# First heads stacked on the chip, opening work inside the first quads, and token lists by bf16 products

**Profiler page.** How to read it: one execution, slowest core, us unless ns; L and a number is a source line. 1 busy time by engine, 2 the same in 40 slices (tenths; PEclk the granted TensorE clock), 3 DMA queues, 4 the chain that set the end, 5 groups by cost and what they waited for, 6 DMA issues and landing times.

```text
span 639.5 us, 13429 instructions
## 1 busy us (share of the span) xinstructions
PE 599.7 (94%) x4071; PEld 526.0 (82%) x4081; DVE 447.4 (70%) x1151; ACT 350.9 (55%) x1120; POOL 312.5 (49%) x397
## 2 busy tenths in 40 slices
PE   7788888999898999999999999997999999999997
PEld 4677766799777999999999999996888888778775
DVE  4696788878857777777777877777599785444424
ACT  2567887643466756665657566664552264443320
POOL 7888886301634333333333333326102777777740
PEclk9799999999999999999999999999899999999999
DMA  5998940040000202010020202050570723323328
GB/s 163 221 156 223 159 55 2 1 155 2 1 1 1 68 2 66 0 42 24 1 64 0 66 0 66 0 166 12 131 207 18 210 86 107 101 99 104 105 74 321
DMA packets 27985, 52.36 MB, mean 82 GB/s; under 512 B 4235, under 2 KB 16011, under 8 KB 27851
## 3 DMA queue, kind: packets, MB, share of 16 engines
q1 hardware_dynamic: 22371, 38.79, 23.3%
q0 software_dynamic: 4512, 12.33, 6.0%
q10 hardware_dynamic: 1056, 0.66, 0.8%
HBM read 39.31 MB, written 12.45 MB: 81 GB/s over the span
## 4 chain that ended last, share of the span: by engine, by line
PE 67%; POOL 9%; DVE 8%; DMA 7%; issue 4%; ACT 3%; SPq 1%; another core or an unknown queue 1%; ACTq 0%; POOLq 0%; DVEq 0%
PE bank L228 45%; PE bank L1134 3%; PE bank L1671 3%; DMA yb<-hx,dst 3%; POOL yb L1486 2%; PE bank L1219 2%; PE bank L1126 2%; DMA hx<-yb 2%; POOL p L620 2%; PE bank L499 2%; PE bank L1599 2%; POOL xg L1481 1%; DMA Gf<-in 1%; DMA x<-in 1%; PE bank L515 1%
## 5 line engine op out<-in xcount | busy, mean ns | idle before, releaser
L273 POOL TENSOR_TENSOR p_sb<-p_sb,prec 128x256 f32<-128x256 f32 (+1 forms) x128 | 62.2, 507 | 165.7 <-DVE prec L267 165.7
L610 ACT ACTIVATE p<-bank,nmax 128x256 f32<-128x256 f32 (+1 forms) x128 | 52.6, 426 | 20.1 <-DVE nmax L602 19.5
L620 POOL TENSOR_TENSOR p<-p,rec 128x512 f32<-128x512 f32 x48 | 50.1, 1053 | 16.6 <-DVE rec L615 16.3
L1486 POOL DMA_INDIRECT yb<-hx,dst x47 | 47.9, 1019 | 18.5 <-issue 12.5
L228 PE MATMUL bank<-hTh,w3h 128*128 128x512 f32 x128 | 52.8, 413 | 1.9 <-DVE hTl L222 1.9
L228 PE MATMUL bank<-hTh,w3l 128*128 128x512 f32 x128 | 50.5, 394 | 0.0
L228 PE MATMUL bank<-hTl,w3h 128*128 128x512 f32 x128 | 50.0, 391 | 0.0
L228 PE MATMUL bank<-G,xTh 128*128 x188 | 49.9, 347 | 0.0
L1671 PE MATMUL bank<-wd,hx 88*128 x188 | 48.9, 383 | 0.0
L1539 ACT ACTIVATE hx<-bank 128x256 f32<-128x256 f32 x47 | 18.1, 385 | 55.2 <-DMA yb<-hx,dst 45.1
L260 ACT ACTIVATE p_sb<-bank,nmax 128x256 f32<-128x256 f32 x64 | 30.5, 476 | 28.2 <-DVE nmax L253 28.2
(11 more groups left out here) (262 smaller groups left out, 2080.1 us busy)
## 6 DMA issues: line engine op xcount, KB each, us to landing
Gf<-in SPq DMA_DIRECT2D x16, 352.0 KB, 5.3
qk<-staged SPq DMA_DIRECT2D x36, 128.0 KB, 6.1
staged<-qk SPq DMA_DIRECT2D x8, 512.0 KB, 8.4
w<-in SPq DMA_DIRECT2D x16, 256.0 KB, 3.0
wd<-in SPq DMA_DIRECT2D x1, 2816.0 KB
wv<-in SPq DMA_DIRECT2D x9, 256.0 KB, 3.5
wo<-in SPq DMA_DIRECT2D x9, 256.0 KB, 2.7
hx<-yb SPq DMA_DIRECT2D x2, 1024.0 KB, 10.2
```

The source lines that it names most:

```text
L273: pool.tensor_tensor(p, p, r.to_broadcast(p.shape), ALU.mult).then_inc(u.pn, 1)
L610: act.activation(job.probs(n % 2)[:, k, :], job.scores()[:, k, :], ACT.Exp, bias=nmax1[:, n % 2, i:i + 1], accum_out=sums1[:, n % 2, i:i + ...
L620: pool.tensor_tensor(p, p, rec1[:, n % 2, job.stats].unsqueeze(2).to_broadcast(p.shape), ALU.mult)\
L1486: pool.indirect_dma_start(yb[:, :], bass.IndirectOffsetOnAxis(ap=dst[:, s:s + 1], axis=0), ysb[:, s % 4, :], None)\
```

**Starting point.**

- time, median of 3 runs: 643.22 us (642.04 to 643.36)
- the profiled execution: time, span: 641.3 us, 639.5 us
- busy PE, DVE, ACT, POOL: 94%, 70%, 55%, 49% of the span
- granted TensorE clock, mean: 0.989
- chain that ended last, by engine: PE 67%, POOL 9%, DVE 8%, DMA 7%, issue 4%, ACT 3%

**Task.**

```python
x = x + attn(layernorm(x), Wq, bq, Wk, bk, Wv, bv, Wo, bo)      # 16 heads of 16
x = x + xattn(layernorm(x), token_ids, ctx, ctx, ctx)           # 4 experts by token id
x = x + ffn(layernorm(x), ...)                                  # below

# in ffn: causal attention of 16 heads of 128, then
logits = x2 @ gate_w.T                                          # 1024 tokens, 16 experts
top_w, top_i = top_k(softmax(logits), 4)
gu = einsum('th,eih->tei', x2, w1); act = silu(g) * u           # 176 inner columns
routed = sum over the four chosen experts of weight * (act @ w2[e].T)
return hid + routed + shared(x2)
```

**Change tried.** In the opening, quad 0 and 1 of batch 0 (chunk 0) no longer go through DRAM: VectorE builds selection matrices, 16 products on TensorE put the rows of the two parts in their stacked places in PSUM, and ScalarE and VectorE copy them out. All that concerns batches 1 to 3, the values of batch 0 and POOL's clearing moves into the jobs of the first quads (`pe_open`, `act_open`, `dve_open`, `pool_open`). In the lists, rows and slots are bf16 tiles with the tile index t innermost, against index tiles that POOL builds; the value is cut into a multiple of 64 and a rest, which makes 94 columns of 47, added up at the end.

```diff
-        F_JOBS = {1: ("qk", 2, 0), 2: ("qk", 2, 1), 3: ("v", 2), 4: ("qk", 3, 0), 5: ("qk", 3, 1), 6: ("wo", 0),
-                  7: ("v", 3), 10: ("wo", 1), 13: ("turn", 0), 14: ("wo", 2), 15: ("turn", 1)}
+        F_JOBS = {2: ("qk", 2, 0), 3: ("qk", 2, 1), 4: ("v", 2), 5: ("qk", 3, 0), 6: ("wo", 0), 7: ("qk", 3, 1),
+                  8: ("v", 3), 10: ("wo", 1), 13: ("turn", 0), 14: ("wo", 2), 15: ("turn", 1)}
...
+        def pe_stack0(pe):
+            pe.wait_ge(s_castc, 4)
+            pe.wait_ge(s_q4, 2)
+            for ps, x, pair in ((S1[0], 0, 0), (S1[1], 1, 0), (S1[2], 0, 1), (F1, 1, 1)):
+                for i in range(2):
+                    m = 2 * pair + i
+                    for r in range(2):
+                        mm = pe.matmul(ps[:, i * T:(i + 1) * T], sel_part(x, r)[:, m * P:(m + 1) * P], qk4[:, 0, 2 * x + r, :],
+                                       start=(r == 0), stop=(r == 1), skip_group_check=True)
+                mm.then_inc(s_tk, 4)
...
+        def act_stack0(act):
+            act.wait_ge(s_kz, PIECES - 2)
+            for pair in range(2):
+                act.wait_ge(s_tk, 4 + 8 * pair)
+                act.activation(qk1[0][:, 0, 2 * pair:2 * pair + 2, :], two(S1[2 * pair][:, :]), ACT.Copy).then_inc(s_qs[0], 24)
+            act.wait_ge(s_tk, 16)
+            for g in range(QUADS):
+                rows = slice(g * (P // QUADS), (g + 1) * (P // QUADS))
+                act.activation(qk1[0][rows, 1 + g, 2:4, :], two(F1[rows, :]), ACT.Copy).then_inc(s_qs[0], 24)
+
+        def dve_stack0(dve):
+            dve.wait_ge(s_kz, PIECES - 2)
+            dve.wait_ge(s_tk, 8)
+            for g in range(QUADS):
+                rows = slice(g * (P // QUADS), (g + 1) * (P // QUADS))
+                dve.tensor_copy(qk1[0][rows, 1 + g, 0:2, :], two(S1[1][rows, :])).then_inc(s_ks[0][g], 48)
...
-            if job is JC and n < B:
-                pool_bo1(pool, n)
+            if job is JC and 2 <= n < B + 2:
+                pool_bo1(pool, n - 2)
...
+        def pe_open(pe, k):
+            if 1 <= k < B:
+                pe_turn1(pe, k)
+            if k == 2:
+                pe.wait_ge(n1.hT, 2)
+                pe.wait_ge(s_qs[0], 96)
+                pe_qk1(pe, 1, 0)
+            elif k == 4:
+                pe_qk1(pe, 1, 1)
+            elif k == 5:
+                pe.wait_ge(s_w1[2], 16)
+                pe_v1(pe, 0)
+            elif k == 6:
+                pe.wait_ge(s_qe1, 6)
+                pe_v1(pe, 1)
...
+        def dve_open(dve, k):
+            if k < B - 1:
+                dve_apply1(dve, k + 1)
+            elif k in (4, 6):
+                dve_split1(dve, 1, k // 2 - 2)
+
+        def pool_open(pool, k):
+            if k in (1, 8, 9):
+                for t in {1: (2, 3), 8: (4, 5), 9: (6, 7)}[k]:
+                    pool_vzero(pool, t)
+            elif 2 <= k < 8:
+                pool_zero1(pool, 1, range(2 * k - 4, 2 * k - 2))
+            elif k == 10:
+                pool.memset(gate[:, :, :], 0.0).then_inc(s_init, 1)
...
+        def pool_index(pool):
+            pool.wait_ge(u3.o, 4 * H3)
+            pool.wait_ge(s_lb, DONE + 32)
+            pool.tensor_copy(rows16, cst[:, C_ROW:C_ROW + P].unsqueeze(2).to_broadcast([P, P, NT])).then_inc(s_ix, 1)
+            pool.tensor_copy(slots16, cst[:, C_SLOT:C_SLOT + SLOTS].unsqueeze(2).to_broadcast([P, SLOTS, NT])).then_inc(s_ix, 1)
...
         def pe_list(pe, k):
-            pe.wait_ge(s_rt, RT_POS + 3 * k + 3)
+            pe.wait_ge(s_rt, RT_POS + 4 * k + 4)
             for t in range(NT):
-                mm = pe.matmul(LS_PS[:, 0:SLOTS], Rk[k][:, t, :], Vk[k][:, t, :], start=(k == 0 and t == 0),
+                mm = pe.matmul(LS_PS[:, 0:2 * SLOTS], Rk[k][:, :, t], Vk[k][:, :, :, t].rearrange("p i s -> p (i s)"), start=(k == 0 and t == 0),
                                stop=(k == TOPK - 1 and t == NT - 1), skip_group_check=True)
...
@@ the order on POOL before the jobs @@
-            for b in range(1, B):
-                pool_stats1(pool, b)
-            for t in range(NT):
-                pool.memset(vb1[:, t, :], 0.0).then_inc(s_vz, 1)
-            pool_zero1(pool, 1)
-            pool.memset(gate[:, :, :], 0.0).then_inc(s_init, 1)
+            pool_stats1(pool, 1)
+            pool_stats1(pool, 2)
+            pool.wait_ge(s_q4, 2)
+            split1(pool, 0, 1)
+            pool_stats1(pool, 3)
+            for t in range(2):
+                pool_vzero(pool, t)
@@ the order on TensorE before the jobs @@
             pe_qk1(pe, 0, 0)
             pe_qk1(pe, 0, 1)
-            pe_turn1(pe, 1)
...
-            pe_v1(pe, 1)
-            pe.wait_ge(s_castc, 2)
-            pe.wait_ge(n1.hT, B)
+            pe_stack0(pe)
+            pe.wait_ge(s_castc, 6)
             for k in range(3 * NQ):
                 pe_job(pe, k)
+                pe_open(pe, k)
```

More of the change, by code:

```diff
@@ L60 @@
 RT_MASK = 9 + 2 * NT
-RT_POS = RT_MASK + 11 + NT
-RT_ESL = RT_POS + 3 * TOPK + 4
-RT_TOK = RT_ESL + 3
+RT_POS = RT_MASK + 14 + NT
+RT_ESL = RT_POS + 4 * TOPK + 4
+RT_TOK = RT_ESL + 4
 def decoder_kernel(nc, x_in, tok_in, ctxT_in, wqT_in, wkT_in, wvT_in, woT_in, vec_in, bo_in, ffn_qk_in, ffn_v_in, ffn_o_in,
@@ L337, in decoder_kernel @@
         S1, PT1, O1, F1 = bank[0:3], bank[3:5], bank[5:7], bank[7]
+        sel = ctxTl[:, :, :, :].rearrange("p e q n -> p (e q n)")
+        s_tk = s_st[0][0]
         class Job:
@@ L427, in pe_v1 @@
         def pe_v1(pe, b):
-            ps = O1[0] if b < 2 else F1
-            if b == 1:
-                pe.wait_ge(s_ve1, 2)
+            ps = O1[0] if b < 1 else F1
             for t in range(2):
@@ L475, in pe_s1 @@
             load, times = stack_home(b, c)
-            pe.wait_ge(s_qs[load], 96 * times)
             pe.wait_ge(s_ks[load][g], 48 * times)
+            if n == 0:
+                pe.wait_ge(s_qs[load], 24 if job is JA else 72)
+                if job is JB:
+                    pe.wait_ge(s_ks[load][1], 48)
+            else:
+                pe.wait_ge(s_qs[load], 96 * times)
             if n:
@@ L578, in sp_stack @@
             if b == 1:
-                sp.wait_ge(s_kz, 2 * PIECES)
+                sp.wait_ge(s_kz, 2 * PIECES - 2)
             elif b >= 2:
@@ L583, in sp_stack, with sel_part, dve_select, two @@
             stack(sp, b, range(CH), range(QUADS), range(QUADS))
+        def sel_part(x, r):
+            return sel[:, (2 * x + r) * HQ * P:(2 * x + r + 1) * HQ * P]
+        def dve_select(dve):
+            dve.wait_ge(s_init, 4)
+            heads = ident[:, :].rearrange("p (h d) -> p h d", d=HD1)
+            for x in range(2):
+                for r in range(2):
+                    dst = sel_part(x, r).rearrange("p (h a e d) -> p h a e d", a=2, e=2, d=HD1)
+                    if r:
+                        dve.tensor_copy(dst[:, :, x, 1 - x, :], heads).then_inc(s_castc, 1)
+                    else:
+                        dst = dst[:, :, 0, :, :] if x else dst[:, :, :, 0, :]
+                        dve.tensor_copy(dst, heads.unsqueeze(2).to_broadcast([P, HC, 2, HD1])).then_inc(s_castc, 1)
+        def pe_stack0(pe):
[4 more added lines that the diff above has]
+                    m = 2 * pair + i
+                    for r in range(2):
+                        mm = pe.matmul(ps[:, i * T:(i + 1) * T], sel_part(x, r)[:, m * P:(m + 1) * P], qk4[:, 0, 2 * x + r, :],
+                                       start=(r == 0), stop=(r == 1), skip_group_check=True)
+                mm.then_inc(s_tk, 4)
+        def two(a):
+            return a.rearrange("p (m n) -> p m n", m=2)
+        def act_stack0(act):
[13 more added lines that the diff above has]
+                dve.tensor_copy(qk1[0][rows, 1 + g, 0:2, :], two(S1[1][rows, :])).then_inc(s_ks[0][g], 48)
         def pool_zero1(pool, i, pieces=range(PIECES)):
@@ L591, in act_v1 @@
             act.wait_ge(s_v1, b + 1)
-            act.wait_ge(s_vz, NT)
-            ps = O1[0] if b < 2 else F1
+            act.wait_ge(s_vz, 2 * (b + 1))
+            ps = O1[0] if b < 1 else F1
             for t in range(2):
@@ L690, in dve_aux1 @@
                 dve_apply2(dve, done[1])
-            if n < 3 and job is not JA and n:
-                for step in ((0, 1), (2,), (3,), (4, 5))[2 * n - 2 + (job is JC)]:
+            if n in (3, 4) and job is not JA:
+                for step in ((0, 1), (2,), (3,), (4, 5))[2 * n - 6 + (job is JC)]:
                     dve_onehot(dve, step)
@@ L734, in pool_job, with act_open, pool_vzero @@
             pool_later(pool, n, job)
+        def pe_open(pe, k):
[13 more added lines that the diff above has]
+                pe_v1(pe, 1)
+        def act_open(act, k):
+            if 1 <= k < B:
+                act_hT1(act, k)
+            if k == 3:
+                act_qk1(act, 1, 0)
+            elif k == 5:
+                act_qk1(act, 1, 1)
+                act_v1(act, 0)
+            elif k == 6:
+                act_v1(act, 1)
+        def dve_open(dve, k):
```

(88 more changed lines are left out.)

**Effect.** Slower: a run takes 0.81% more time than it did.

The changed kernel takes 647.09 us (median of 10 runs, 644.75 to 650.99) beside 642.39 us for the kernel before in the same runs: ratio 1.0081, 95% interval 1.0055 to 1.0108. It is slower by about 5 us. The profiled execution took 647.83 us with a span of 646.0 us.

A forecast was written before the change was run, and what follows sets the result against it. It took the DRAM path to bound the opening, busy POOL and PE the first quads, and PE's products the lists. From 643.2 it took 4.5 for the opening and 4 for the lists: 634.7 us, between 629 and 640.

The forecast's parts named there:

- First scores near 15.3, 9.8 us earlier: Opening, batch 0: after VectorE's split near 13 and selection products to 15, first scores start near 15.3 instead of 25.11.
- 3 to 6 of these 9.8 us stay: First attention: work moved into the first quads takes much of the opening's 9.8 us back; 3 to 6 left, say 4.5.
- The list products fall from 7.0 to 2.5 us: Lists on PE: bf16 with one pass instead of two, but 94 columns for 47, takes 2.5 us, 4.5 less.
- The expert slots shift with the lists, 4 us: After the lists: gathers wait for the lists, so the expert slots shift whole, counted as 4 us.
- The strongest way to slower, late stacks, 646 us: Quads 2 and 4 stall for late stacks beyond the opening's gain, lists gain nothing: 646 us; slower had chance 0.07.
- 18 transfers ahead of the first scores: Opening before the change: 18 transfers back from DRAM lie between batch 0's rows leaving PSUM and the first scores.

**Why the prediction was wrong.**

The forecast was 634.7 us, 8.5 us faster, and 647.1 was measured, outside the range of 629 to 640.

- *First scores near 15.3, 9.8 us earlier*: nearly right, 16.18 and 8.9 us. With the opening part of the change alone they came at 15.37, and that kernel lost as much.
- *3 to 6 of these 9.8 us stay*: this step failed. It priced the work moved into the first quads (groups of four heads) at 3.8 to 6.8 us, 5.3 in the sum. The first attention's quads, from the first score product to the last job's, take 103.3 us in place of 87.7. The 15.6 us more eat the 8.9 and leave a lag of 6.7 us.

**The main cause is the work that was moved into the quads of the first attention.** Before, it ran ahead of them, side by side with the transfers; inside, it takes the turns of engines that the quads already use, and it brings waits. With the opening part of the change alone the kernel has a ratio of 1.0077 to the kernel before; with the list part alone 0.9992. And with the stacking on the chip but the preparation left in front, the quads take 87.3 us again.

The error of thought shows in TensorE's busy times. The sum counted some 9 us of products that move (8.4 were: 15.30 us of work ahead of the first score before, 9.05 after, 2.1 of these new), but charged only 5.3 us for all that moves, as if part of it went into gaps of the quads. None did. From the first score product to that of quad 9, TensorE is busy 45.4 us before and 55.1 after, 9.7 more, and idle 6.2 before and 12.4 after, 6.2 more, of which 4.8 are one wait. Counted with the preparation, from 4.0 us to quad 9, it is busy 60.7 us before and 64.2 after, and idle 12.0 before and 15.5 after: both grew. Of the work, 2.1 us are the 16 new selection products. As long as the products take what they take, no order of this work could have won more than the 12.0 us of idle time less these 2.1, and the change made the idle time longer. I never made that sum, nor that of POOL, which had most of its clearing and the bias additions to fit between normalisations.

The 15.6 us more by place, as the profiled execution has them: 6.8 in quads 0 to 3 (TensorE busy 5.0 longer, idle 1.8 longer); 4.9 waiting ahead of quad 4; 2.1 in quads 4 and 5, at a granted clock of 0.79; 2.0 in quads 6 to 8, where a fill of 1.7 us came to quad 8; from quad 9 on 0.3 less. What undoing them showed:

- The 4.9 us of waiting had two limits, each hiding the other: batch 1's rows landed at 50.3, and with them out of the way POOL's normalisation of quad 3 was done only at 49.6. With the transfers of batch 1 cut in two, so that the first half starts early, the time did not move (1.0088); with POOL's additions and clearings put later alone it got worse (1.0142); with both it was 1.0075, within the interval of the changed kernel (1.0055 to 1.0108).
- With the value products of batch 3 also moved from quad 8 to quad 12 the ratio was 1.0030 (1.0005 to 1.0054). Most of what that execution gained lies in quads that this last move does not touch, so its worth is likely and not shown.
- With VectorE's token masks, which the change had taken from quads 1 and 2 to 3 and 4, moved on to quads 11 and 12, quad 9 came 1.6 us ahead of the kernel before, but quads 12 and 13 took 15.5 us in place of 10.9, and the ratio was 1.0110.

So no one wait is the loss, and no run with the work inside the quads was as fast as the kernel before. In the changed kernel TensorE is busy 82%, POOL 79% and VectorE 70% of the time from the first score to quad 9, in quads 6 to 8 POOL even 93%. What was put into later quads made those longer: the value products quads 12 and 13 from 10.9 to 12.0 us, the masks on top of them to 15.5.

- *The granted clock* was in no term of the sum. In the kernel before it was 0.50 (the lower of its two levels, 1.2 of 2.4 GHz) from 25.1 to 31 us, right after TensorE had stood still for 2.9 us, which the change removed (1.00 from 15 to 45); in the changed kernel TensorE stood still for 4.8 us ahead of quad 4, and the clock was 0.69 from 51 to 60, against 1.00 there before. From 4.0 us to quad 9 its mean is 0.95 before and 0.96 after: the low stretch changed its place and is not the loss.
- *The list products fall from 7.0 to 2.5 us*: mis-sized; they take 5.7, and only 0.7 of the 1.3 us saved lie on the chain. A product of 94 columns lying 16 bytes apart takes 0.18 us in the row. With the columns side by side eight products take 0.70 us and not 1.54, but then VectorE's two products a list take 1.9 to 2.2 us each in place of 0.34, and the kernel was slower (1.0125). The Trainium skill, page "SBUF — State Buffer", section "Door 1: The DMA port swizzle", says that SBUF is read in lines of 16 bytes and that an access which crosses to a new line pays a penalty; the trace agrees in direction, by these 0.70 and 1.54 us.
- *The expert slots shift with the lists, 4 us*: failed. The first gather gained 0.5 us against the start of its stretch. VectorE does the residual, the slots' expert numbers and the token numbers in this order (3.4 us from the first to the last), and the residual waits for a shared product that stands on TensorE behind two of the four lists. The other two ran beside it. In the kernel before they had ended at 489.88, and VectorE came to the token numbers at 490.03, so shortening them had nothing to give. The list part alone was within 0.4% of the kernel before (0.9967 to 1.0016).
- *The strongest way to slower, late stacks, 646 us*: this came true in part. Batch 1's rows came late, released at 39.06 in place of 34.07, and quad 4 waited 4.9 us, but quad 2 did not wait for its transfers, the wait was less than the 8.9 us gained, and with it removed the time stayed. That 646 lies so near to 647.1 is in part luck. I gave slower a chance of 0.07.
- *18 transfers ahead of the first scores*: misread, though no term used it. In the kernel before 12 transfers carry the half of batch 0 that the first scores need, 6 issued by SyncE and 6 by ScalarE; SyncE's other 12 carry the second half.

What stays open: which of the moved pieces cost the 6.8 us in quads 0 to 3; executions of like kernels differ there by 2.7 us (29.2 to 31.9), with a granted clock of 1.00 in the shorter and 0.95 in the longer one. Why POOL's later additions and clearings alone made the kernel slower was not settled. Neither was whether the stacking on the chip by itself would gain: with it alone the ratio was 1.0046, but there one operation of VectorE took 9.6 us beside POOL's clearing and held the first scores back to 30.77.

**What to carry to other kernels.**

Before work is moved from a preparation into a loop, add up each engine's busy and idle time over preparation and loop together: the start comes earlier by all the work that is moved, the end only by idle time of the busiest engine that the new order fills, here at most 9.9 us (12.0 of idle time less 2.1 of new products), and in fact none was won. Each engine's queue in the loop must also have the room, in order, where the piece is put. When a wait is taken away, look for the next one right behind it in the trace before counting its length as a gain. An operand layout that suits the engine that reads it may be paid by the one that writes it, here 0.84 us less for a list on TensorE and some 3 us more on VectorE: price both.

**What the runs showed of the hardware.**

- In one run, that with the stacking alone, an operation of VectorE was held beside POOL's clearing. This `h<-x` operation of 128 x 256 took 9.63 us beside 8 + 12 clearings and one small one that POOL ran back to back, and ended 0.14 us after the last of them; beside the same kind of row in the kernel before the same operation took at most 0.72 us. In the changed kernel and in one run VectorE's first selection copy took 2.47 and 2.75 us: it began inside a row of seven clearings and ended 0.14 and 0.15 us after it. With the opening alone it began just before that row (6.92 and 7.06 us) and took 0.29, and then the first of the clearings took 1.55 us in place of 0.53. The Trainium skill, page "SBUF — State Buffer", section "Who interferes with whom", says that VectorE and GpSimd share one port pair under an exclusive lock. The trace agrees that the two do not run side by side here, with 9.63 us; that the wait goes on over 21 POOL instructions in one kernel and not in the other is this case's own finding, and its cause was not tested.
- Beside a mask on VectorE (1.40 us, bf16 from int32) a normalisation on POOL took 1.49 us in place of 1.04, in the run with the value products of batch 3 moved to quad 12.
- In the changed kernel twelve transfers of 128 KB from the staged rows took from 39.06 to 50.30 us to issue and land, 7.56 of it behind the last issue on the chain.
